# Cross-attention stage: ACT lays a whole ctx tile in one step, 4:4 dequantisation, earlier x loads

## The chip, the cores and the metric

The kernel runs on one core of a Trainium2 chip. Its time is the device time of one execution in microseconds (us). The engines are TensorE (PE; PEld is its weight load), VectorE (DVE), ScalarE (ACT), GpSimd (POOL) and SyncE (SP), which here issues nearly all DMAs.

## The reference

The inputs are `x` and `ctx`, both 4 x 1024 x 1024 in float32. Two gated blocks are added to `x`:

```
q8_x(v):   per row and block of 128: e4m3(v * 448/amax) * amax/448, amax >= 1e-4
q8_w(w):   per block of 128 x 128:   e4m3(w * 448/amax) * amax/448, amax >= 1e-6
x = x + tanh(g_xattn) * einsum('emk,enk->emn', q8_x(layernorm(x)), q8_w(ctx))
x = x + tanh(g_ffn)   * mixture_block(layernorm(x))
```

`mixture_block` scores every row with `w_router`, takes the best 128 of 1024 rows in each of 4 batches through attention and an MLP (4096 wide), and returns the other rows as they are. The change touches the first line alone.

## The kernel before

`gated_cross_attention` is the first stage. It goes through the 4096 rows of x in 32 tiles of 128 rows (t), 8 to a batch; ctx has 32 tiles of 128 rows as well (c), and 8 of them make the matrix that a batch of x is multiplied with. Each engine runs its own list of instructions, written as a loop over steps r from -14 to 33; one step works on several tiles at different stages, and semaphores tie the lists together. An engine goes through its list in order, so a wait holds everything behind it. Steps -14 to -4 prepare ctx tiles only; x begins at r = -3 (`FIRST_X`); PE multiplies tile r in step r, 0 to 31.

A ctx tile c is measured (DVE, c_amax, L311), and every four tiles the scales are made with two small PE turns (transposes). Then POOL multiplies it into units (L299), ACT takes its magnitude times 2^20 (`mag`, L504), and DVE rounds with two operations: L371 ("c_magic") and L375, which writes `c_q`. PE turns `c_q` into `ps_c` (`turn_ctx`, L531). ACT `lay`s it (L438): eight ACTIVATEs, one for each block of 128 columns, scale `ps_c` into the high half `w_hi`, eight more into the low half `w_lo`. PE may turn the next tile into `ps_c` only when the last `w_lo` of this one is written (`w_lo_ready`).

An x tile t is normalised by ACT from `x_ring` into `xq` (L477), with scales that POOL makes for four tiles at a time (`row_stats`, `nmr` L268). DVE finds its maxima (L350) and inverse scales (L354), POOL makes units (L276), ACT the magnitude (L469), DVE rounds (L391, L393). Then `xq` is multiplied by its scales again: blocks 0 to `ON_ACT` - 1 by ACT (L483), the rest by POOL (L294). PE turns it into `ps_t` (`turn_x`, L521); ACT copies it to `a_hi` (L450), and DVE makes `a_lo` = `ps_t` - `a_hi` (L367). PE multiplies `a_hi w_hi`, `a_hi w_lo` and `a_lo w_hi` for 8 blocks and two halves of 512 columns: 48 matmuls a tile (L597). The turns stand between them: that of ctx ahead of matmul 12, that of x ahead of matmul 28. DVE then writes `x1` (L360), ACT takes its squares (L459), POOL the row's statistics (L280 to L290), DVE its score (L385), and ACT makes the base of the output (L491).

`mag` is one buffer for both magnitudes, so each of them waits for the rounding that read the one before. Both magnitudes, the squares, both halves of a ctx tile, the normalising, five dequantised blocks, the base and `a_hi` all stand in ACT's list. DMAs are issued by SP in order: ctx tiles to `c_slot` (six places at first, among them `x_ring[2]` and `x_ring[3]`) and once more, for the measuring, to `c_ahead`; x tiles to `x_ring` and `x_ahead`.

Of the kernel before, what the change touches and what calls it, by code (L numbers as in the profile page):

```python
# [17 lines left out]
P = 128  # L18
# [54 lines left out]
def gated_cross_attention(nc, ctx, g):  # L73
# [12 lines left out]
    with ExitStack() as st:  # L86
# [62 lines left out]
        ON_ACT = 5  # L149
# [42 lines left out]
        with nc.Block() as block:  # L192
            @block.sync
            def _(sp):
# [9 lines left out]

                for c in range(RESIDENT):
                    load_ctx(c)
                load_ctx_ahead(RESIDENT)
                sp.dma_start(g_raw[:, 0:1], g.g_xattn.unsqueeze(0).broadcast_to([P, 1])).then_inc(S["gates_in"], 16)
# [3 lines left out]
                for r in range(FIRST, LAST_STEP + 1):  # L212
# [4 lines left out]
                    if is_tile(r + 3):  # L217
                        t = r + 3
                        if t >= XR:
                            sp.wait_ge(S["x1_ready"], t - XR + 1)  # L220
                        elif t >= 2:
                            sp.wait_ge(S["c_rounded"], t + 3)
                        sp.dma_start(x_ring[t % XR][:, :], x_rows[t * P:(t + 1) * P, :]).then_inc(x_in[t % XR], 16)
# [190 lines left out]
            def _(act):  # L414
# [15 lines left out]
                def lay(c, scale, out, ready):  # L430
                    w = c // NT
                    act.wait_ge(S["c_turned"], c + 1)
                    act.wait_ge(S["c_hi_scale"], c // GROUP + 1)
                    act.wait_ge(S["c_lo_scale"], c // GROUP + 1)
                    if w >= 2:
                        act.wait_ge(S["products"], (w - 1) * NT)
                    for k in range(KB):
                        last = act.activation(out[w % 2][:, k, (c % NT) * P:(c % NT + 1) * P], ps_c[:, k * P:(k + 1) * P], ACT.Copy, scale=of_tile(scale, c)[:, k:k + 1])  # L438
                    last.then_inc(S[ready], 1)

                for r in range(FIRST, LAST_STEP + 1):
# [3 lines left out]
                    if is_tile(r + 1):  # L445
                        t, i = r + 1, (r + 1) % 2
                        act.wait_ge(S["x_turned"], t + 1)
                        if t >= 2:
                            act.wait_ge(S["products"], t - 1)
                        act.activation(a_hi[i].rearrange("p k c -> p (k c)"), ps_t[:, :], ACT.Copy).then_inc(S["a_hi_ready"], 1)  # L450
                    if is_tile(r + 8):
                        lay(r + 8, c_slo, w_lo, "w_lo_ready")
# [7 lines left out]
                    tally(ranked_in(r)[:1])  # L460
                    if r < TILES:
                        keep_row(r + 1, 0)
                    if is_tile(r + 2):
# [5 lines left out]
                        act.activation(mag[:, :], xq[i][:, :], ACT.Abs, scale=ROUND).then_inc(S["x_magnitude"], 1)  # L469
                    tally(ranked_in(r)[1:2])  # L470
# [24 lines left out]
                    if is_tile(r + 9) and r >= FIRST_X:  # L495
                        lay(r + 9, c_shi, w_hi, "w_hi_ready")
                    if is_tile(r + 10):
                        c = r + 10
                        act.wait_ge(S["c_units"], c + 1)
                        if c:  # L500
                            act.wait_ge(S["c_rounded"], c)
                        if upto(r + 3):
                            act.wait_ge(S["x_rounded"], upto(r + 3))
                        act.activation(mag[:, :], c_slot(c)[:, :], ACT.Abs, scale=ROUND).then_inc(S["c_magnitude"], 1)  # L504
                    if is_tile(r + 9) and r < FIRST_X:
                        lay(r + 9, c_shi, w_hi, "w_hi_ready")

            @block.tensor
            def _(pe):
# [53 lines left out]
                for r in range(FIRST, LAST_STEP + 1):  # L563
# [14 lines left out]
                    for h in range(2):  # L578
# [4 lines left out]
                        for k in range(KB):  # L583
                            for left, right in ((a_hi, w_hi), (a_hi, w_lo), (a_lo, w_hi)):
                                if n == 2:
                                    turn_scales(r)
                                if n == 12:
                                    turn_ctx(r)
                                if n == 14:
                                    spread_scores(r, 0)  # L590
                                if n == 28:
# [1086 lines left out]
```

## Time and profile before

| | |
|---|---|
| three runs, us | 1537.69, 1536.84, 1530.94 (median 1536.84) |
| profiled execution, us | 1530.78, span 1529.1 |
| busy in the span | PE 89%, PEld 72%, DVE 63%, ACT 48%, POOL 42% |
| cross-attention stage | from the start to about 530 us |

The stage can be seen in the page's 40 slices of 38 us each: in slices 1 to 14 DVE and ACT are busy for seven to nine tenths, and afterwards they fall to half and less. From slice 24 on PE is busy throughout, with the projections and the MLP. A busy PE in the page is not PE at its peak, since the ends of matmuls are modelled; the distance between starts says more. The idle time that a row of the timeline shows in brackets is that of its engine just before it, with what ended it.

### The profile page before, as it was taken

To read this page: it belongs to the slowest core of one execution; us is meant where nothing else is said; L and a number is where in the kernel's file an instruction comes from. 1 tells how busy PE (TensorE), PEld (TensorE's weight loads), DVE (VectorE), ACT (ScalarE), POOL (GpSimd) and SP (SyncE) were. 2 spreads that over 40 slices of the span, in tenths; PEclk is the share of its full clock that TensorE was granted. 3 is DMA by queue.
4 is the path that set the end of the run, shared out by engine and by line. 5 is a ranking of instruction groups with operands and counts; after the bars stand their busy time and mean duration, and the time that the engine had idled before them with its cause. 6 is when DMAs were issued, how large, how long until landed. Compare 5 with 4: busy or idle time off the path is not lost. (4 is left out here: it accounts for less than half of the span.)

```text
span 1529.1 us, 19411 instructions
## 1 busy us (share of the span) xinstructions
PE 1353.5 (89%) x6486; PEld 1100.3 (72%) x6487; DVE 959.9 (63%) x1410; ACT 727.4 (48%) x1402; POOL 638.2 (42%) x436
## 2 busy tenths in 40 slices
PE   1299999999898638999999899999999999999997
PEld 0187777677777426777777778888888888888886
DVE  7889888887777667777777714445655165246412
ACT  5788888888767643444433432333322122122210
POOL 3356566566444332222222234343434343434342
PEclk9999999999999859999999999999999999999999
DMA  4656766665333232221111144333343433343331
GB/s 170 228 184 215 235 232 208 221 224 196 123 133 111 112 109 72 66 56 56 55 55 55 27 159 117 83 83 104 89 108 85 108 84 110 82 110 82 110 82 55
DMA packets 179711, 183.28 MB, mean 120 GB/s; under 512 B 6040, under 2 KB 153536, under 8 KB 179648
## 3 DMA queue, kind: packets, MB, share of 16 engines
q1 hardware_dynamic: 177344, 174.11, 36.7%
q0 software_dynamic: 2304, 8.39, 1.5%
q8 instruction: 32, 0.52, 0.1%
q14 instruction: 31, 0.25, 0.1%
HBM read 146.82 MB, written 35.65 MB: 119 GB/s over the span
## 5 line engine op out<-in xcount | busy, mean ns | idle before, releaser
L633 POOL TENSOR_TENSOR w_rest<-w_staged,w_top 128x2048 fp32r<-128x2048 f32 x72 | 331.9, 4609 | 578.8 <-ACT w_top L629 578.8
L629 ACT ACTIVATE w_top<-w_staged 128x2048 fp32r<-128x2048 f32 x72 | 137.7, 1913 | 232.8 <-PE ps_d L1533 124.0
L597 PE MATMUL ps_o<-w_hi,a_hi 128*128 128x512 f32 x512 | 206.0, 402 | 16.2 <-issue 16.2
L597 PE MATMUL ps_o<-w_lo,a_hi 128*128 128x512 f32 x512 | 204.5, 399 | 0.0
L597 PE MATMUL ps_o<-w_hi,a_lo 128*128 128x512 f32 x512 | 203.1, 397 | 0.0
L1506 DVE TENSOR_TENSOR o_lo<-act_t,o_hi 128x512 f32 x32 | 142.7, 4460 | 36.2 <-ACT o_hi L1450 36.2
L597 PEld LDWEIGHTS ps_o<-w_hi,a_hi 128*128 128x128 f32 x512 | 97.2, 190 | 43.8 <-issue 24.9
L597 PEld LDWEIGHTS ps_o<-w_hi,a_lo 128*128 128x128 f32 x512 | 97.3, 190 | 20.6
L1193 PE MATMUL ps_proj<-h_hi,w_top 128*128 128x512 f32 x256 | 105.7, 413 | 6.5 <-DVE w_rot L1115 5.8
L597 PEld LDWEIGHTS ps_o<-w_lo,a_hi 128*128 128x128 f32 x512 | 97.4, 190 | 18.0
L1513 DVE TENSOR_TENSOR x_t<-x_t,ps_d 128x512 f32 x32 | 22.0, 686 | 133.3 <-PE ps_d L1533 133.3
L1193 PE MATMUL ps_proj<-h_hi,w_rest 128*128 128x512 f32 x256 | 102.1, 399 | 0.0
L1193 PE MATMUL ps_proj<-h_lo,w_top 128*128 128x512 f32 x256 | 102.1, 399 | 0.0
L1533 PE MATMUL ps_a<-h_hi,w_top 128*128 128x512 f32 x256 | 100.0, 390 | 1.2 <-DVE h_lo L1482 1.2
L1533 PE MATMUL ps_b<-h_hi,w_top 128*128 128x512 f32 x256 | 99.8, 390 | 0.0
L1533 PE MATMUL ps_b<-h_hi,w_rest 128*128 128x512 f32 x256 | 99.8, 390 | 0.0
L1533 PE MATMUL ps_a<-h_hi,w_rest 128*128 128x512 f32 x256 | 99.8, 390 | 0.0
L1533 PE MATMUL ps_a<-h_lo,w_top 128*128 128x512 f32 x256 | 99.8, 390 | 0.0
L1533 PE MATMUL ps_d<-o_hi,w_rest 128*128 (+1 forms) x256 | 99.7, 390 | 0.0
L1533 PE MATMUL ps_d<-o_lo,w_top 128*128 (+1 forms) x256 | 99.7, 390 | 0.0
L1533 PE MATMUL ps_d<-o_hi,w_top 128*128 (+1 forms) x256 | 99.7, 390 | 0.0
L1533 PE MATMUL ps_b<-h_lo,w_top 128*128 128x512 f32 x256 | 99.7, 390 | 0.0
(288 smaller groups left out, 3085.8 us busy)
## 6 DMA issues: line engine op xcount, KB each, us to landing
x_ahead<-in_x_dram SPq DMA_DIRECT2D x32, 512.0 KB, 3.2
x_ring<-in_x_dram SPq DMA_DIRECT2D x32, 512.0 KB, 5.5
hidden_dram<-x SPq DMA_DIRECT2D x32, 512.0 KB, 4.1
out_dram<-x SPq DMA_DIRECT2D x32, 512.0 KB, 3.8
w_staged<-in_L_ffn_w_gate_dram SPq DMA_DIRECT2D x32, 512.0 KB, 4.2
w_staged<-in_L_ffn_w_up_dram SPq DMA_DIRECT2D x32, 512.0 KB, 5.5
w_staged<-in_L_ffn_w_down_dram SPq DMA_DIRECT2D x32, 512.0 KB, 4.5
c_ahead<-in_ctx_dram SPq DMA_DIRECT2D x26, 512.0 KB, 5.7
```

Of the source, the lines that this page charges most:

```text
L597: last = pe.matmul(ps_o[i][:, cols], left[i][:, k, :], right[w][:, k, cols], start=n % (3 * KB) == 0, stop=n % (3 * KB) == 3 * KB - 1)
L629: act.activation(self.hi[slot][:, :, :], self.staged[slot][:, :, :], ACT.Copy).then_inc(self.hi_ready, 1)
L633: pool.tensor_tensor(self.lo[slot][:, :, :], self.staged[slot][:, :, :], self.hi[slot][:, :, :].bitcast(F32), ALU.subtract).then_inc(self. ...
L1193: last = pe.matmul(out[:, :], left[:, k, cols], right[:, k, :], start=t == 0, stop=t == 3 * KB - 1)
L1506: dve.tensor_tensor(g.o_lo[:, at, :], act_t[:, :].unsqueeze(1), g.o_hi[:, at, :].bitcast(F32), ALU.subtract).then_inc(S["act_lo"], 1)
L1513: dve.tensor_tensor(here, here, ps_d[h][:, :].unsqueeze(1), ALU.add).then_inc(added[h], 1)
L1533: last = pe.matmul(out[:, :].unsqueeze(1), left[:, k, cols], part[:, bass.ds(at + k, 1), :], start=start and t == 0, stop=stop and t == 3 ...
```

## The change

- In ACT's step, `a_hi` of tile r + 1 is followed by the magnitude of ctx tile r + 9 (before: of r + 10, at the end of the step), by all eight `w_hi` of ctx tile r + 8 (before: of r + 9, at the end of the step), by the squares, four `w_lo` of r + 8, the magnitude of x, and the other four `w_lo`. `lay` gets a first and an end block for that; it tells `w_lo_ready` after the last.
- `ON_ACT` is 4, so ACT dequantises four blocks of x and POOL four (before: five and three).
- PE turns ctx ahead of matmul 20 (before 12) and x ahead of matmul 30 (before 28).
- SP issues the first two x tiles right behind the first seven ctx loads; before, they came one at r = -3 and one at r = -2.

```diff
--- before.py
+++ after.py
@@ -146,7 +146,7 @@
 
         FIRST, LAST_STEP = -14, TILES + 1
         FIRST_X = -3
-        ON_ACT = 5
+        ON_ACT = 4
 
         def c_slot(c):
             return (*c_in, *x1, x_ring[2], x_ring[3])[c] if c < RESIDENT else c_in[c % 2]
@@ -202,9 +202,18 @@
                         sp.wait_ge(S["c_amaxed"], c)
                     sp.dma_start(c_ahead[:, :], ctx_rows[c * P:(c + 1) * P, :]).then_inc(S["c_ahead_in"], 16)
 
+                def load_x(t):
+                    if t >= XR:
+                        sp.wait_ge(S["x1_ready"], t - XR + 1)
+                    elif t >= 2:
+                        sp.wait_ge(S["c_rounded"], t + 3)
+                    sp.dma_start(x_ring[t % XR][:, :], x_rows[t * P:(t + 1) * P, :]).then_inc(x_in[t % XR], 16)
+
                 for c in range(RESIDENT):
                     load_ctx(c)
                 load_ctx_ahead(RESIDENT)
+                for t in range(2):
+                    load_x(t)
                 sp.dma_start(g_raw[:, 0:1], g.g_xattn.unsqueeze(0).broadcast_to([P, 1])).then_inc(S["gates_in"], 16)
                 sp.dma_start(g_raw[:, 1:2], g.g_ffn.unsqueeze(0).broadcast_to([P, 1])).then_inc(S["gates_in"], 16)
                 sp.dma_start(wr_all[:, :], g.w_router.unsqueeze(0).broadcast_to([P, D])).then_inc(S["wr_in"], 16)
@@ -214,13 +223,8 @@
                         rows = slice((r - 1) * P, r * P)
                         sp.wait_ge(S["x1_ready"], r)
                         sp.dma_start(g.hidden[rows, :], x1[(r - 1) % 2][:, :]).then_inc(S["x1_stored"], 16)
-                    if is_tile(r + 3):
-                        t = r + 3
-                        if t >= XR:
-                            sp.wait_ge(S["x1_ready"], t - XR + 1)
-                        elif t >= 2:
-                            sp.wait_ge(S["c_rounded"], t + 3)
-                        sp.dma_start(x_ring[t % XR][:, :], x_rows[t * P:(t + 1) * P, :]).then_inc(x_in[t % XR], 16)
+                    if is_tile(r + 3) and r + 3 >= 2:
+                        load_x(r + 3)
                     if RESIDENT <= r + 11 < TILES:
                         load_ctx(r + 11)
                     if is_tile(r + 8):
@@ -427,16 +431,17 @@
                             act.wait_ge(S["compared"], (b - 1) * NT)
                         act.activation(score_rows[b][:, h * T // 2:(h + 1) * T // 2], ps_row[:, :], ACT.Copy).then_inc(S["row_copied"], 1)
 
-                def lay(c, scale, out, ready):
+                def lay(c, scale, out, ready, first=0, end=KB):
                     w = c // NT
                     act.wait_ge(S["c_turned"], c + 1)
                     act.wait_ge(S["c_hi_scale"], c // GROUP + 1)
                     act.wait_ge(S["c_lo_scale"], c // GROUP + 1)
                     if w >= 2:
                         act.wait_ge(S["products"], (w - 1) * NT)
-                    for k in range(KB):
+                    for k in range(first, end):
                         last = act.activation(out[w % 2][:, k, (c % NT) * P:(c % NT + 1) * P], ps_c[:, k * P:(k + 1) * P], ACT.Copy, scale=of_tile(scale, c)[:, k:k + 1])
-                    last.then_inc(S[ready], 1)
+                    if end == KB:
+                        last.then_inc(S[ready], 1)
 
                 for r in range(FIRST, LAST_STEP + 1):
                     if r == FIRST_X - 1:
@@ -448,8 +453,16 @@
                         if t >= 2:
                             act.wait_ge(S["products"], t - 1)
                         act.activation(a_hi[i].rearrange("p k c -> p (k c)"), ps_t[:, :], ACT.Copy).then_inc(S["a_hi_ready"], 1)
+                    if is_tile(r + 9):
+                        c = r + 9
+                        act.wait_ge(S["c_units"], c + 1)
+                        if c:
+                            act.wait_ge(S["c_rounded"], c)
+                        if upto(r + 2):
+                            act.wait_ge(S["x_rounded"], upto(r + 2))
+                        act.activation(mag[:, :], c_slot(c)[:, :], ACT.Abs, scale=ROUND).then_inc(S["c_magnitude"], 1)
                     if is_tile(r + 8):
-                        lay(r + 8, c_slo, w_lo, "w_lo_ready")
+                        lay(r + 8, c_shi, w_hi, "w_hi_ready")
                     tally(ranked_in(r - 1)[2:])
                     if is_tile(r - 1):
                         t, i = r - 1, (r - 1) % 2
@@ -458,6 +471,8 @@
                             act.wait_ge(S["scored"], t)
                         act.activation(junk[:, :], x1[i][:, :], ACT.Square, bias=facts_of(NEG_MEAN, t), accum_out=facts_of(SQUARES, t)).then_inc(S["x1_squares"], 1)
                     tally(ranked_in(r)[:1])
+                    if is_tile(r + 8):
+                        lay(r + 8, c_slo, w_lo, "w_lo_ready", end=KB // 2)
                     if r < TILES:
                         keep_row(r + 1, 0)
                     if is_tile(r + 2):
@@ -467,6 +482,8 @@
                             act.wait_ge(S["x_rounded"], r + 2)
                         act.wait_ge(S["c_rounded"], upto(r + 10))
                         act.activation(mag[:, :], xq[i][:, :], ACT.Abs, scale=ROUND).then_inc(S["x_magnitude"], 1)
+                    if is_tile(r + 8):
+                        lay(r + 8, c_slo, w_lo, "w_lo_ready", first=KB // 2)
                     tally(ranked_in(r)[1:2])
                     if is_tile(r + 3):
                         t, i, n = r + 3, (r + 3) % 2, (r + 3) // GROUP
@@ -492,18 +509,6 @@
                     if r >= TILES:
                         keep_row(r + 1, 0)
                     keep_row(r + 1, 1)
-                    if is_tile(r + 9) and r >= FIRST_X:
-                        lay(r + 9, c_shi, w_hi, "w_hi_ready")
-                    if is_tile(r + 10):
-                        c = r + 10
-                        act.wait_ge(S["c_units"], c + 1)
-                        if c:
-                            act.wait_ge(S["c_rounded"], c)
-                        if upto(r + 3):
-                            act.wait_ge(S["x_rounded"], upto(r + 3))
-                        act.activation(mag[:, :], c_slot(c)[:, :], ACT.Abs, scale=ROUND).then_inc(S["c_magnitude"], 1)
-                    if is_tile(r + 9) and r < FIRST_X:
-                        lay(r + 9, c_shi, w_hi, "w_hi_ready")
 
             @block.tensor
             def _(pe):
@@ -584,11 +589,11 @@
                             for left, right in ((a_hi, w_hi), (a_hi, w_lo), (a_lo, w_hi)):
                                 if n == 2:
                                     turn_scales(r)
-                                if n == 12:
-                                    turn_ctx(r)
                                 if n == 14:
                                     spread_scores(r, 0)
-                                if n == 28:
+                                if n == 20:
+                                    turn_ctx(r)
+                                if n == 30:
                                     turn_x(r)
                                 if n == 34:
                                     spread_scores(r, 1)
```

ACT, one step of the steady state, before (`junk` is the squares, `x_1` an `x1`):

```order
L450 ACTIVATE a_hi<-ps_t 128x1024
L438 ACTIVATE w_lo<-ps_c,c_slo 128x128 x8
L459 ACTIVATE junk,token_facts<-x_1,token_facts 128x1024
L469 ACTIVATE mag<-xq 128x1024
L477 ACTIVATE xq<-x_ring,nmr,rstd 128x1024
L483 ACTIVATE xq<-xq,x_scale 128x128 x5
L491 ACTIVATE x_1<-x_1,e_all 128x1024
L438 ACTIVATE w_hi<-ps_c,c_shi 128x128 x8
L504 ACTIVATE mag<-shared_row 128x1024
```

and the same step now:

```order
L455 ACTIVATE a_hi<-ps_t 128x1024
L463 ACTIVATE mag<-c_in 128x1024
L442 ACTIVATE w_hi<-ps_c,c_shi 128x128 x8
L472 ACTIVATE junk,token_facts<-x_1,token_facts 128x1024
L442 ACTIVATE w_lo<-ps_c,c_slo 128x128 x4
L484 ACTIVATE mag<-xq 128x1024
L442 ACTIVATE w_lo<-ps_c,c_slo 128x128 x4
L494 ACTIVATE xq<-x_ring,nmr,rstd 128x1024
L500 ACTIVATE xq<-xq,x_scale 128x128 x4
L508 ACTIVATE x_1<-x_1,e_all 128x1024
```

The magnitude of ctx and `w_hi` moved from ahead of `a_hi` to behind it, and the low half is in two pieces around the magnitude of x.

SP, from the last of the first seven ctx loads on, before:

```order
L203 DMA c_ahead<-in_ctx_dram 128x1024
L208 DMA g_raw<-in_g_xattn_dram 128x1
L209 DMA g_raw<-in_g_ffn_dram 128x1
L210 DMA wr_all<-in_L_ffn_w_router_dram 128x1024
L230 DMA x_ahead<-in_x_dram 128x1024
L203 DMA c_ahead<-in_ctx_dram 128x1024
L230 DMA x_ahead<-in_x_dram 128x1024
```

and now:

```order
L203 DMA c_ahead<-in_ctx_dram 128x1024
L210 DMA x_ring<-in_x_dram 128x1024 x2
L217 DMA g_raw<-in_g_xattn_dram 128x1
L218 DMA g_raw<-in_g_ffn_dram 128x1
L219 DMA wr_all<-in_L_ffn_w_router_dram 128x1024
L234 DMA x_ahead<-in_x_dram 128x1024
L203 DMA c_ahead<-in_ctx_dram 128x1024
```

Two x tiles go ahead of the gates, the router's weights and `x_ahead`.

## Rows read from the trace of the kernel before

**Rows 1.** stretch: us, busy us (instructions) of PE, PEld, DVE, ACT, POOL; clock, DMA, GB/s

```profile
113.53:338.88 225.35, 208.11 (x1036) 161.11 (x1035) 201.13 (x283) 192.95 (x449) 140.68 (x160) 1.00 0.65 225
```

**Rows 2.** waits in that stretch: who waited for whom, us in total, times, longest

```profile
DVE a_lo L367 <- ACT a_hi L450: 22.1, 17, 1.5
ACT xq L483 <- DVE xq L393: 19.9, 16, 1.8
...
ACT mag L469 <- DVE c_q L375: 9.2, 16, 0.6
```

**Rows 3.** timeline, DVE, one step, one late row: start, us, instruction [idle before, releaser]

```profile
268.56 1.23 DVE L367 TENSOR_TENSOR a_lo<-ps_t,a_hi 128x1024 fp32r<-128x1024 f32 x1 [1.53 <-ACT a_hi L450]
269.70 1.22 DVE L371 SCALAR_TENSOR_TENSOR shared_row<-mag,shared_row 128x1024 f32<-128x1024 f32 x1
270.95 1.23 DVE L375 SCALAR_TENSOR_TENSOR c_q<-mag,shared_row 128x1024 bf16<-128x1024 f32 x1
...
273.38 1.23 DVE L391 SCALAR_TENSOR_TENSOR xq<-mag,xq 128x1024 f32<-128x1024 f32 x1
274.64 1.23 DVE L393 SCALAR_TENSOR_TENSOR xq<-mag,xq 128x1024 f32<-128x1024 f32 x1
...
282.54 1.23 DVE L367 TENSOR_TENSOR a_lo<-ps_t,a_hi 128x1024 fp32r<-128x1024 f32 x1 [1.01 <-ACT a_hi L450]
...
395.21 1.22 DVE L367 TENSOR_TENSOR a_lo<-ps_t,a_hi 128x1024 fp32r<-128x1024 f32 x1 [2.40 <-ACT a_hi L450]
```

**Rows 4.** timeline, ACT, the same step

```profile
270.38 1.25 ACT L459 ACTIVATE junk<-x,token_facts 128x1024 bf16<-128x1024 f32 x1
...
272.29 1.06 ACT L469 ACTIVATE mag<-xq 128x1024 f32<-128x1024 f32 x1 [0.57 <-DVE c_q L375]
...
275.90 1.57 ACT L483 ACTIVATE xq<-xq,x_scale 128x128 f32<-128x128 f32 x5 [1.42 <-DVE xq L393]
277.38 1.23 ACT L491 ACTIVATE x<-x,e_all 128x1024 f32<-128x1024 f32 x1
278.51 2.13 ACT L438 ACTIVATE w_hi<-ps_c,c_shi 128x128 fp32r<-128x128 bf16 x8
280.51 1.09 ACT L504 ACTIVATE mag<-c_in 128x1024 f32<-128x1024 f32 x1
281.46 1.05 ACT L450 ACTIVATE a_hi<-ps_t 128x1024 fp32r<-128x1024 f32 x1
282.36 2.21 ACT L438 ACTIVATE w_lo<-ps_c,c_slo 128x128 fp32r<-128x128 bf16 x8
```

**Rows 5.** timeline, PE: turns of ctx in early steps, a turn of x

```profile
92.54 0.62 PE L531 MATMUL ps_c<-ident_b,c_q 128*128 128x128 bf16 x8
...
104.88 0.62 PE L531 MATMUL ps_c<-ident_b,c_q 128*128 128x128 bf16 x8
...
277.53 1.09 PE L521 MATMUL ps_t<-ident,xq 128*128 128x128 f32 x8 [0.45 <-ACT xq L483]
```

**Rows 6.** timeline, POOL, the same step

```profile
276.02 0.83 POOL L294 TENSOR_TENSOR xq<-xq,x_scale 128x384 f32<-128x384 f32 x1
...
279.91 1.90 POOL L276 TENSOR_TENSOR xq<-xq,x_inv 128x1024 f32<-128x1024 f32 x1 [1.21 <-DVE x_inv L354]
```

**Rows 7.** waits from 408 to 530 us

```profile
PE ps_t L521 <- ACT xq L483: 11.3, 5, 2.6
```

**Rows 8.** timeline, POOL and ACT, the first x tile

```profile
53.89 0.20 POOL L268 TENSOR_TENSOR nmr<-neg_mean,rstd 128x4 f32<-128x4 f32 x1
...
57.36 1.24 ACT L477 ACTIVATE xq<-x_ring,nmr,rstd 128x1024 f32<-128x1024 f32 x1 [3.97 <-DMA x_ring<-in_x_dram]
...
72.74 1.05 ACT L450 ACTIVATE a_hi<-ps_t 128x1024 fp32r<-128x1024 f32 x1
```

**Rows 9.** timeline, POOL and DVE side by side in the opening

```profile
44.13 2.82 POOL L299 TENSOR_TENSOR shared_row<-shared_row,c_inv 128x1024 f32<-128x1024 f32 x1 [5.26 <-DMA shared_row<-in_ctx_dram]
...
45.23 2.80 DVE L375 SCALAR_TENSOR_TENSOR c_q<-mag,x_ring 128x1024 bf16<-128x1024 f32 x1
```

## The prediction

> **What bounds the kernel now.** I read the page first (PE 89% busy, the long tail of the span one unbroken row of matmuls), then the table of stretches, the waits of the stretch that the diff touches, and the timeline of one step in it. All edits lie in the cross-attention stage, which takes the first 530 of 1529 us; what follows starts when it ends and is not changed.
>
> The stage runs 32 tiles. The stretch from 113.53 to 338.88 [rows 1] begins with one a_lo (L367) and ends at the start of the sixteenth after it, so a step takes 225.35 / 16 = 14.08 us, and no engine is full: DVE is busy 201 us of 225, ACT 193 [rows 1]. The waits say why: DVE sits idle for a_hi 22.1 us in 17 waits, ACT for the rounding of x 19.9 us in 16, ACT for c_q 9.2 us in 16 [rows 2]. ACT and DVE wait for each other, once or twice in every step. That is one chain, and it closes on itself [rows 3, 4]. From start to start: a_lo to c_magic (L371) 1.14, to c_q (L375) 1.25, then ACT's mag of x 1.34 later, DVE's magic 1.09, its rounding 1.26, ACT's dequantising 1.26, base (L491) 1.48, w_hi 1.13, mag of ctx 2.00, a_hi 0.95, and DVE's next a_lo 1.08. The sum is 13.98 us, which is the distance of the two a_lo, 268.56 to 282.54. So two ACT jobs that the next a_lo has no need of, w_hi (2.00) and mag of ctx (0.95), and base (1.13), stand on the loop only because a_hi is queued behind them.
>
> **The change part by part.**
>
> *The high half first.* a_hi now comes right behind base, and mag of ctx, w_hi, Square and four of the eight w_lo follow it, while DVE does a_lo, c_magic and c_q. The loop that was 13.98 becomes: a_lo to the dequantising 7.34 as before, four blocks instead of five (1.57 busy for five [rows 4], so 1.27 for four), 0.06 until PE turns x (275.90 + 1.57 = 277.47 to 277.53), 1.09 for the turn [rows 5], an estimated 0.05 to a_hi, 1.08 to a_lo: 10.9 us. It no longer decides. What is late next:
> - DVE itself. The waits for a_hi are gone at best, which leaves (225.35 - 21.6) / 16 = 12.73 us of its own work a step (22.1 less the 0.5 before the first a_lo).
> - PE. In the first steps, where nothing stopped it, PE turned one ctx tile at 92.54 and the next at 104.88 [rows 5]: 12.34 us a step.
> - ACT: the same jobs as before without its two waits and one block, 14.08 - (19.9 + 9.2) / 16 - 0.30 = 12.0 us.
> - The new loop through the low half: a_hi 0.90, mag of ctx 0.95, w_hi 2.00, Square 1.34 (270.38 to 272.29 less the wait of 0.57), four w_lo 1.1 (half of 2.21), mag of x 1.06, four w_lo 1.1, then PE's turn of ctx 0.62, ten matmuls 2.2 (each (12.34 - 0.62 - 1.09) / 48 = 0.22), turn of x 1.09: 12.4 us [rows 4, 5]. PE may not overwrite ps_c before the last w_lo, so the turn of ctx moved from matmul 12 to 20 has that much more time, and needs it.
> So 12.73 is the floor. Mag of x must be ready when DVE has done c_magic, c_q and the score, 4.82 after a_lo; by the ACT list it can start 6.3 after a_hi, and a_hi is then about 2.65 before a_lo (1.57 of it slack): 3.7 after a_lo, just when c_q ends. So it hides, with about 0.1 to spare; every fourth step POOL's row statistics come ahead of its x units (1.90 us [rows 6]) and push them into c_magic, an estimated 0.3. I take 12.9 for the step. Ends: 12.73 (no wait is left) and 13.5 (half of the gain eaten by such waits). 16 steps x (14.08 - 12.9) = 18.9 us (21.6 to 9).
>
> *The last four ctx steps* (338.88 to 395.21, 14.08 each): DVE no longer measures ctx and waits 2.40 for a_hi [rows 3], so PE's 12.34 and the loop of 12.4 bound. I take 12.5: 4 x 1.58 = 6.3 us (7 to 2).
>
> *Dequantisation 4:4.* ACT loses one block, 0.30 us. POOL's part grows from 384 columns (0.83) to 512; with 1.90 for 1024 [rows 6] a straight line gives 1.04, starting 0.12 after ACT's: done before ACT's 1.27. It also delays POOL's ctx units behind it by 0.2. They then end 10.4 after a_lo (7.34 + 0.12 + 1.04 + 1.90), and ACT asks for them behind the next a_hi, at 9.8 + 0.90 = 10.7: free, and 0.2 a step if that cover is gone.
>
> *The turn of x at matmul 30.* On the steps of the fourth batch, where score rows are spread, PE stands at that turn five times, 11.3 us in all [rows 7]. Two more matmuls ahead of the wait (2 x 0.22) and the shorter dequantising (0.30) are worth 0.74 each: 3.5 us. Ends 0 and 4.5 (with a little from the step that leads into them).
>
> *The first two x tiles.* Before, ACT stood 3.97 us for the x_ring tile until 57.36, though its scales were ready at 54.09 [rows 8]. The tile, now issued right behind the first ctx tiles, is there; its bytes queue behind the seven ctx tiles that are needed first. So 3.2 us at that place, and the transfers of ctx beside it no longer share with x_ring. The ctx tile whose mag stood behind this x goes first too. Between this place and the first matmul there is again an ACT-DVE chain, so it may give back 2 or win 1. From the first matmul on PE is full for two steps [rows 5], before as after; the third already falls to DVE's bound. Together 5 us (2.5 to 6.5).
>
> *Sum*: 18.9 + 6.3 + 3.5 + 5 = 33.7 us of the profiled execution's 1530.8 (span 1529.1 and 1.7 around it): 1497. That execution lies at the lowest of the three runs, 6 below their median; the runs shown do not say which level the next ones take, so I add half: 1500.
>
> **The rule that speaks against it.** DVE and POOL got in each other's way in the opening: a c_q took 2.80 us instead of 1.23, beside a POOL multiplication that took 2.82 instead of 1.90; DVE ran on when POOL had ended [rows 3, 6, 9]. In the steady step the two are kept apart by the very idle time that the change removes: POOL's x units ended at 281.81 (279.91 + 1.90), 1.87 before the c_magic that comes 1.14 after the a_lo at 282.54. Without an idle time of up to 1.53 [rows 3] this distance is some 0.35. The Trainium skill ("SBUF — State Buffer", section "SBUF: two separate sides") says that a VectorE operation with two SBUF inputs and a GpSimd operation that reads SBUF hold a shared pair of ports as an exclusive lock, the other one blocked fully. By that rule the trace agrees, and moving a block to POOL beside a full DVE would add to the step whatever overlaps. What that would come to is worked out below, from the two rows, as two rivals.
>
> **The rivals.**
> - *The low-half loop binds* (17%): it is only 0.3 under DVE's work, and splitting a job of ACT and breaking PE's row of matmuls at other places may cost more than the rows show. For it: PE stands at the turn of x already (0.45 before 277.53). Against it: its turn of ctx has no wait [rows 5]. At 13.4 a step 20 x 0.68 + 5 + 2 = 20.6 us: 1510, with the half 1513.
> - *Ports, one block a step* (5%, no change): c_q's excess of 1.57 once a step makes 14.3; 20 x 0.22 lost, 8.5 won outside: 1526.7, with the half 1530. For it: [rows 9]. Against it: in the steady step the same instructions run at their short durations [rows 3, 6].
> - *Ports, two blocks a step* (4%, slower): POOL late by one rounding is late again for c_magic, and ACT's mag of ctx behind POOL's units. 12.73 + 2 x 1.57 = 15.9 a step; 20 x 1.8 - 8.5 = 27 us slower: 1558, with the half 1561. It decides from 1.8 us of blocking a step on (12.73 + 1.8 = 14.08 + 8.5 / 20).
> - *DVE full* (74%): the forecast, its own range 1490 to 1507.
>
> **How the numbers follow.** About 0.5% (8 us) is what a measurement of this kernel can tell from no change. The forecast and the first rival are faster by more: 0.91. Same 0.05, slower 0.04. The range takes in the ends: all the high ends give 21.6 + 7 + 4.5 + 6.5 = 39.6, so 1491 without the half; the first rival reaches 1513, and the six us between runs lie inside. 1490 to 1515.
>
> **What would show it.** Right: a_lo to a_lo 12.7 to 13.0 between the third and the nineteenth tile; the wait of DVE for a_hi near zero, ACT's wait for the rounding gone or turned into a wait for PE's turn; no wait for x_ring at the first x; the first a_hi near 69 instead of 72.74 [rows 8]. Wrong: c_magic or c_q above 1.3 us (ports); PE standing before the turn of ctx (low half); steps still near 14. Wrong in the head: the first a_hi after 71.

## The result, and the profile after

The changed kernel takes 1498.46 us, the median of four runs (1495.84 to 1500.49), the kernel before beside it 1535.62 us (1530.94 to 1537.69). The ratio is 0.9761, 95% interval 0.9732 to 0.979: 2.4% faster, and within 2 us of the forecast of 1500. The profiled execution has a span of 1495.7 us against 1529.1, 33.4 us less; the sum in the prediction came to 33.7.

The table gives for every kernel of this study the times that carry the argument: when a_lo of tile 3 begins (the head), the sixteen steps from there to a_lo of tile 19, the four steps to tile 23, the eight steps to tile 31, when that last a_lo begins, and the median of the timed runs. All but the last column is from the profiled execution, in us. The medians come from four sets of runs; beside them the kernel before took 1535.62 (changed), 1535.19 (late_x, turns_12_28, no_split, five_blocks), 1532.74 (early_x_alone, dve_more, no_pow, stats_later) and 1534.79 (the other four), so medians of different sets can be off against each other by 1 to 3 us.

| kernel | a_lo(3) | 16 steps | 4 steps | 8 steps | a_lo(31) | median |
|---|---|---|---|---|---|---|
| before | 113.53 | 225.35 | 56.33 | 109.21 | 504.42 | 1535.62 |
| changed | 108.81 | 205.54 | 49.95 | 105.68 | 469.98 | 1498.46 |
| changed_again | 109.05 | 205.02 | 49.96 | 105.69 | 469.72 | 1499.11 |
| late_x | 112.53 | 205.37 | 49.92 | 105.70 | 473.52 | 1502.30 |
| early_x_alone | 111.18 | 225.35 | 56.34 | 109.17 | 502.04 | 1530.50 |
| turns_12_28 | 110.29 | 218.65 | 52.99 | 109.96 | 491.89 | 1520.06 |
| no_split | 112.24 | 214.38 | 52.90 | 106.53 | 486.05 | 1512.39 |
| five_blocks | 109.22 | 206.45 | 49.88 | 109.50 | 475.05 | 1502.61 |
| dve_more | 111.89 | 211.15 | 50.30 | 105.37 | 478.71 | 1504.89 |
| before_dve_more | 115.36 | 225.97 | 56.37 | 109.17 | 506.87 | 1535.85 |
| no_pow | 109.14 | 203.06 | 49.14 | 105.67 | 467.01 | 1494.82 |
| stats_later | 109.86 | 204.37 | 49.00 | 105.77 | 469.00 | 1496.67 |
| load_first | 109.68 | 204.25 | 49.93 | 105.68 | 469.54 | 1496.25 |
| load_first_stats_later | 109.39 | 202.34 | 48.97 | 105.85 | 466.55 | 1494.76 |

From a_lo(31) to the end of the span the fourteen traces lie between 1024.6 and 1027.3 us, in no order: what follows the stage is unchanged but for that scatter. So a_lo(31), 34.44 us earlier, is the sharper measure of the change.

The stretch of sixteen steps in the changed kernel, as a row of the table of stretches (its form as in [rows 1]):

```profile
108.81:314.35 205.54, 202.48 (x1034) 161.77 (x1033) 200.27 (x284) 189.88 (x434) 150.39 (x161) 1.00 0.71 246
```

Almost the same number of matmuls and nearly the same busy times now fill 205.54 us instead of 225.35: PE stands idle for 3 us of them and DVE for 5. The waits of that stretch, to be held against [rows 2]:

```profile
ACT xq L494 <- DMA x_ring<-in_x_dram: 5.0, 7, 1.4
ACT xq L500 <- DVE xq L397: 4.8, 10, 0.8
...
DVE xq L395 <- ACT mag L484: 2.5, 5, 0.6
ACT mag L484 <- DVE c_q L379: 2.2, 6, 0.4
ACT junk L472 <- POOL token_facts L284: 1.8, 2, 0.9
...
PE ps_c L536 <- ACT w_lo L442: 1.4, 2, 0.7
```

DVE's 22.1 us for a_hi are gone without a row left; ACT's 19.9 us for the rounding are 4.8, its 9.2 for c_q 2.2. The first row, ACT's wait for the transfer of the x tile, was 3.2 us in eight steps before, where ACT stood for the rounding right behind it.

A step in which nothing is late, on DVE (start, length, line, operation; some rows are left out, and neither they nor these carry an idle time):

```profile
198.62 1.22 DVE L371 TENSOR_TENSOR a_lo<-ps_t,a_hi 128x1024 fp32r<-128x1024 f32 x1
199.76 1.21 DVE L375 SCALAR_TENSOR_TENSOR shared_row<-mag,shared_row 128x1024 f32<-128x1024 f32 x1
201.01 1.23 DVE L379 SCALAR_TENSOR_TENSOR c_q<-mag,shared_row 128x1024 bf16<-128x1024 f32 x1
...
204.70 1.23 DVE L397 SCALAR_TENSOR_TENSOR xq<-mag,xq 128x1024 f32<-128x1024 f32 x1
...
209.80 1.25 DVE L364 SCALAR_TENSOR_TENSOR x<-ps_o,gates,x_ring 128x1024 f32<-128x1024 f32 x1
...
210.98 0.27 DVE L319 TENSOR_REDUCE c_top<-ps_row 32x1 f32<-32x128 f32 x1
211.29 0.14 DVE L321 TENSOR_SCALAR c_scale<-c_top 32x1 f32<-32x1 f32 x1
211.36 1.20 DVE L371 TENSOR_TENSOR a_lo<-ps_t,a_hi 128x1024 fp32r<-128x1024 f32 x1
```

Back to back from 198.62 to 210.98, where the next a_lo would stand if two small operations on the scales' maximum did not come first: 12.36 us, and 12.74 with them. Compare [rows 3], where the same list had a hole ahead of a_lo. The step behind this one has four more small operations on the scales, after c_q, and takes 12.74 as well.

### The profile page after: what moved, and what is told of

It reads as the page before. It is cut to its first block and busy times, and to the rows that moved or that the text cites. A ratio compares the mean times of both kernels' runs of the same rounds, so it can differ in the third digit from the quotient of the medians.

```text
span 1495.7 us, 19427 instructions
## 1 busy us (share of the span) xinstructions
PE 1348.0 (90%) x6486; PEld 1103.0 (74%) x6487; DVE 960.8 (64%) x1410; ACT 720.3 (48%) x1370; POOL 650.3 (43%) x436
## 5 line engine op out<-in xcount | busy, mean ns | idle before, releaser
L602 PE MATMUL ps_o<-w_lo,a_hi 128*128 128x512 f32 x512 | 200.7, 392 | 0.0
```

Of the source, the lines that this page charges most:

```text
L602: last = pe.matmul(ps_o[i][:, cols], left[i][:, k, :], right[w][:, k, cols], start=n % (3 * KB) == 0, stop=n % (3 * KB) == 3 * KB - 1)
```

## The experiments

**late_x, early_x_alone: what the two early tiles are worth.** The first puts the loads of the changed kernel back, the second adds them to the kernel before.

```diff
late_x, against the changed kernel
-                for t in range(2):
-                    load_x(t)
-                    if is_tile(r + 3) and r + 3 >= 2:
+                    if is_tile(r + 3):
                         load_x(r + 3)
early_x_alone, against the kernel before
                 load_ctx_ahead(RESIDENT)
+                for t in range(2):
+                    sp.dma_start(x_ring[t % XR][:, :], x_rows[...]).then_inc(x_in[t % XR], 16)
...
-                    if is_tile(r + 3):
+                    if is_tile(r + 3) and r + 3 >= 2:
```

> The changed kernel with the first two x tiles loaded where they were before (behind the ctx tile of their step), all else as changed. My theory, that the head's part of the gain is the wait of ACT for the first x tile: that wait of 3 to 4 us is back in the head, the first a_hi falls near 72.5 instead of 69.0, the third a_lo 3 to 5 us later than 108.8, and the time is 3 to 5 us above the changed kernel's (about 1502); the steps stay at 12.85. Rival, that the order of ACT alone shortens the head and the x tile would be hidden now: within 1 us of the changed kernel.

> The kernel before with the first two x tiles loaded behind the first ctx tiles, and nothing else of the change. My theory: ACT's wait of 3.97 us for the first x tile goes, the first a_hi comes 2.5 to 4 us earlier than 72.74, the steps stay at 14.08, and the time is 2.5 to 4.5 us below the kernel before. Rival, that the ctx tiles now arrive later and the chain of ACT and DVE in the head takes the gain back: within 1 us. Second rival, that the early x matters only together with the new order: within 1 us as well, but with the first x normalised at 54 and ACT waiting later in the head.

The first x normalised, on ACT, in the changed kernel, in late_x and in early_x_alone (the bracket is the idle time ahead of the row and what ended it):

```profile
54.19 1.24 ACT L494 ACTIVATE xq<-x_ring,nmr,rstd 128x1024 f32<-128x1024 f32 x1 [0.61 <-POOL nmr L272]
...
62.06 1.06 ACT L484 ACTIVATE mag<-xq 128x1024 f32<-128x1024 f32 x1 [1.94 <-DVE c_q L379]
...
69.01 1.02 ACT L455 ACTIVATE a_hi<-ps_t 128x1024 fp32r<-128x1024 f32 x1 [2.06 <-PE ps_t L526]
```
```profile
57.33 1.24 ACT L492 ACTIVATE xq<-x_ring,nmr,rstd 128x1024 f32<-128x1024 f32 x1 [3.48 <-DMA x_ring<-in_x_dram]
...
64.67 1.06 ACT L482 ACTIVATE mag<-xq 128x1024 f32<-128x1024 f32 x1 [2.06 <-DVE c_q L377]
...
71.61 1.02 ACT L453 ACTIVATE a_hi<-ps_t 128x1024 fp32r<-128x1024 f32 x1 [2.06 <-PE ps_t L524]
```
```profile
54.19 1.24 ACT L479 ACTIVATE xq<-x_ring,nmr,rstd 128x1024 f32<-128x1024 f32 x1 [0.78 <-POOL nmr L270]
...
70.31 1.05 ACT L452 ACTIVATE a_hi<-ps_t 128x1024 fp32r<-128x1024 f32 x1
```

In late_x the wait of 3.48 us is back, a_lo(3) is 3.72 later and the steps after it do not move; its median is 3 to 4 us above the changed kernel's, though the two timed ratios to before, 0.9781 (0.9758 to 0.9804) and 0.9761, do not separate them by themselves. Its first a_hi comes at 71.61, not near 72.5: ACT is 3.14 later at the first x and 2.60 at the first a_hi. The rival that the order hides the tile has fallen. Alone, in the kernel before, the tiles bring a_lo(3) forward by 2.35, a little less than I had expected; the timed ratio is 0.9982 (0.9966 to 0.9997). The order without the tiles gives 113.53 - 112.53 = 1.0. Together they give 4.7 (4.5 in the second profile). The 1.4 over their sum is little more than the scatter of that head: in the kernels that share it, a_lo(3) lies between 108.81 and 109.86, so the early tiles are worth 2.7 to 3.7 us in the new order.

**turns_12_28: how near is the loop through the low half?**

```diff
-                                if n == 20:
+                                if n == 12:
                                     turn_ctx(r)
-                                if n == 30:
+                                if n == 28:
                                     turn_x(r)
```

> The changed kernel with PE's turns at matmul 12 (ctx) and 28 (x) instead of 20 and 30. My theory, that the loop through the low half (a_hi, mag, w_hi, Square, eight w_lo with mag of x between them, turn of ctx, the matmuls up to the turn of x, turn of x) is only 0.3 under DVE's work: with sixteen matmuls between the turns in the place of ten it is 12.4 + 6 x 0.22 = 13.7 us, the step goes from 12.85 to about 13.7, PE stands before the turn of ctx for the last w_lo in every step, and the time is 15 to 20 us above the changed kernel's, about 1515. Rival, that DVE is so much the longer that the places of the turns don't matter in the regular steps: 0 to 3 us above, from the steps of the fourth batch alone.

Waits of its sixteen steps (110.29 to 328.94):

```profile
ACT a_hi L455 <- PE ps_t L526: 21.5, 16, 1.5
...
PE ps_c L536 <- ACT w_lo L442: 16.8, 16, 1.1
```

The step is 218.65 / 16 = 13.67, against 13.7 from the sum, and PE stands before the turn of ctx for the last w_lo in all sixteen. From one a_hi to the next it is 13.55 to 13.58 in twelve of the sixteen and some 13.95 in the other four, so the loop itself is 0.1 shorter than the sum said. The whole is 21.9 us up to a_lo(31), over the 15 to 20: the eight steps behind it lose 4.3 as well, which I had left out. Taken back by six matmuls (1.33), the loop is 12.25 in the changed kernel, 0.1 under DVE's 12.36; with the steps that are longer in either it is 12.3 on average, 0.3 under DVE's 12.63 (worked out below). So the two turns are not decoration: without them less than two fifths of the gain in these twenty steps are left (6.7 of 19.8 us and 3.3 of 6.4).

**no_split: all eight w_lo ahead of the mag of x.**

```diff
                     if is_tile(r + 8):
-                        lay(r + 8, c_slo, w_lo, "w_lo_ready", end=KB // 2)
+                        lay(r + 8, c_slo, w_lo, "w_lo_ready")
...
-                    if is_tile(r + 8):
-                        lay(r + 8, c_slo, w_lo, "w_lo_ready", first=KB // 2)
```

> The changed kernel with all eight w_lo of a ctx tile in one go ahead of the mag of x, instead of four before and four behind it. My theory, that laying the tile in one go needs the split because mag of x would otherwise stand behind 1.1 us more of ACT: from one a_hi to the next then 0.90 + 0.95 + 2.00 + 1.34 + 2.2 to the mag of x, and 1.09 + 1.26 + 1.26 + 1.27 + 0.06 + 1.09 + 0.05 back to a_hi, 13.5 us a step; DVE waits for the mag of x in every step; 0.6 x 16 + 1 x 4 = 14 us above the changed kernel's, 8 to 16. Rival, that it is the place of a_hi alone that gives the gain: within 2 us of the changed kernel.

```profile
ACT xq L492 <- DMA x_ring<-in_x_dram: 14.3, 15, 1.6
...
DVE xq L395 <- ACT mag L484: 11.3, 12, 1.6
...
ACT xq L498 <- DVE xq L397: 7.5, 12, 1.4
```

The step is 13.40 against 13.5, with DVE's magic waiting for the mag of x in twelve of sixteen and not in every one; the timed median is 13 to 14 us above the changed kernel's. The regular step is 13.19, 0.3 under the sum, and the mean comes near it through longer steps, two of 14.75 among them (of the kind shown further below, with POOL late). ACT's wait for x_ring is the largest row here, but in twelve steps ACT stands behind it for DVE's rounding all the same (the last row). Moving a_hi forward is not enough: what is put behind it must be short enough not to close another loop.

**five_blocks: is the 4:4 split part of it?**

```diff
-        ON_ACT = 4
+        ON_ACT = 5
```

> The changed kernel with the dequantisation split 5:3 between ACT and POOL as before. My theory: the regular steps are bound by DVE and do not move (12.85), the five steps of the fourth batch at which PE waits for the dequantised x lose 0.3 each, so 1 to 2 us above the changed kernel's. Rival one, that the loops through ACT decide the step: 0.3 x 20 + 1.5 = 7 us above. Rival two, that the larger part on POOL beside a full DVE costs more by the ports than it gives ACT: 1 to 5 us below.

The sixteen steps lose 0.9 us and the four behind them nothing, so the first rival falls and the second too (it is not faster). But the eight steps of the fourth batch lose 3.8, not 1.5, and the timed median is 3.5 to 4.2 above the changed kernel's two, not 1 to 2. The five waits for the dequantised x did grow as expected, from 7.0 to 8.4 us in sum:

```profile
PE ps_t L526 <- ACT xq L500: 8.4, 5, 2.1
```

The step that leads into them lost 0.5, and the largest part stands in one step of 18.02 instead of 16.12. Its turn of x, and the granted clock around it (PEclk is the column after the five engines):

```profile
416.96 1.58 PE L526 MATMUL ps_t<-ident,xq 128*128 128x128 f32 x8 [2.10 <-ACT xq L500]
```
```profile
core 0: us, PE busy (x) PEld busy (x) DVE busy (x) ACT busy (x) POOL busy (x), PEclk, DMA share, GB/s
...
414.00:418.00 4.00, 1.90 (x11) 1.42 (x10) 3.90 (x7) 3.62 (x7) 1.87 (x2) 0.93 0.00 0
418.00:422.00 4.00, 4.00 (x16) 3.31 (x15) 0.05 (x2) 0.97 (x3) 1.00 (x2) 0.65 0.79 281
422.00:426.00 4.00, 4.00 (x19) 3.28 (x18) 3.29 (x8) 3.81 (x8) 1.01 (x3) 1.00 0.30 117
```

The eight transposes took 1.58 us where they take 1.09, and the clock was granted at 0.65 on average over the next 4 us, part of it at the lower of its two levels, after PE had stood 2.10 us. By the column PEclk that is 4 x 0.07 + 4 x 0.35 = 1.7 us of full clock, an estimate, and about what this step lost beyond its 0.3. A wait of that size has not always done so: the same trace has a second one of 2.10, and the kernel before three of 2.55, with the clock at 1.00 behind each. So this part of the 3.8 does not show what the split is worth.

**dve_more, before_dve_more: the same operation on top, in either kernel.**

```diff
...
+                        dve.bn_stats(bn[q % 2][:, 12:18], x_ahead[:, 0:D // 2])
                         for h in range(2):
                             dve.bn_stats(bn[q % 2][:, 6 * h:6 * h + 6], ...)
```

> The changed kernel with one more bn_stats of 128x512 (0.64 us) in each DVE step, whose result nobody reads. My theory, that DVE's own work is the bound of the steps now: 16 steps x 0.6 = 10 us above the changed kernel, and up to 2 more from the head; the step is 13.4 to 13.5. Rival, that another engine or loop binds and DVE has slack in the step: 0 to 3 us above.

> The kernel before with the same extra bn_stats of 128x512 (0.64 us) in each DVE step. My theory: before, DVE had 22.1 us of waits for a_hi in seventeen steps and the extra operation stands outside the loop of 13.98 us, so the step stays at 14.08 and the time is 0 to 2 us above the kernel before. Rival, that DVE's work was on the path before as well: 8 to 12 us above.

(`bn` is made wider for the extra result.) In the kernel before it costs 0.6 us over sixteen steps (14.12 instead of 14.08), and the timed ratio is 1.0009 (0.9991 to 1.0026); DVE's wait for a_hi has paid for most of it:

```profile
DVE a_lo L367 <- ACT a_hi L451: 14.6, 17, 1.4
```

That is 14.6 where [rows 2] have 22.1. In the changed kernel a step without other trouble goes from 12.36 to 12.95, the whole of the operation, and the timed median rises by 6 (in the trace a_lo(31) comes 8.7 later, 3.1 of it from the head, where I had put up to 2). So DVE's own work is the length of such a step now and was not before. Over the sixteen, though, it is 5.6 us and not the 10 expected: 16 x 0.59 = 9.4 were put in and 3.8 came back. Some of those steps were held by something else, which the next three kernels name.

**no_pow, stats_later, load_first: what is left above DVE's work.** In the traces of the changed kernel, sixteen steps of 12.36 would be 197.8; the small operations on the scales of ctx add 0.38 in eight of them (in four ahead of a_lo, in four behind c_q), and the scores of a finished batch 0.68 in two (128x8, 0.64 and 0.71 us busy): 202.2, or 12.63 a step. The kernel has 205.5. The 3.4 above DVE's list stand in five steps: 13.79 and 13.73 where the list is 12.74, 13.48 and 13.19 where it is 13.04, 13.13 where it is 12.36. One of the first two (13.79), on POOL, DVE and ACT:

```profile
144.51 1.00 POOL L269 TENSOR_TENSOR rstd<-ve,const_all 128x4 f32<-128x4 f32 x1
...
145.81 1.90 POOL L280 TENSOR_TENSOR xq<-xq,x_inv 128x1024 f32<-128x1024 f32 x1
147.67 1.17 POOL L284 TENSOR_TENSOR token_facts<-e_all,const_all 128x1 f32<-128x1 f32 x1
```
```profile
144.96 0.20 DVE L358 RECIPROCAL x_inv<-x_scale 128x8 f32<-128x8 f32 x1
...
147.40 1.40 DVE L375 SCALAR_TENSOR_TENSOR shared_row<-mag,shared_row 128x1024 f32<-128x1024 f32 x1
...
152.13 1.23 DVE L395 SCALAR_TENSOR_TENSOR xq<-mag,xq 128x1024 f32<-128x1024 f32 x1 [0.61 <-ACT mag L484]
```
```profile
148.88 1.15 ACT L472 ACTIVATE junk<-x,token_facts 128x1024 bf16<-128x1024 f32 x1 [0.88 <-POOL token_facts L284]
```

x_inv is there at 145.16; POOL, at its row statistics, takes up the x units only at 145.81 and ends at 147.71, in the first third of a microsecond of c_magic. c_magic then takes 1.40 instead of 1.21 (0.19 more, where both ran side by side for 0.31), and POOL's negative mean, an operation on 128x1 that takes 0.19 in other steps, ends only when c_magic ends. Square waits 0.88 for it, and DVE's magic, three jobs on, 0.61 for the mag. These rows agree with what the Trainium skill ("SBUF — State Buffer", section "SBUF: two separate sides") says of the lock between a VectorE operation with two SBUF inputs and GpSimd: one of the two stands fully blocked.

Two other steps of the sixteen have the same row statistics and take their 12.74 and 12.73 all the same. In them the scores of a finished batch delay x_inv, and POOL is through its row statistics by then: ahead of the step shown first its x units begin at 197.61, right behind x_inv (197.52), and end at 199.51, before the c_magic at 199.76.

```diff
no_pow
-                    pool.tensor_tensor(rstd[i][:, :], ve[i][:, :], of_group(half_neg), ALU.pow)...
+                    pool.tensor_tensor(rstd[i][:, :], ve[i][:, :], of_group(one), ALU.mult)...
stats_later (POOL)
+                    if r == FIRST_X:
+                        row_stats(GROUP - 1)
...
                         pool.tensor_tensor(facts_of(NEG_MEAN, t), ...).then_inc(S["x1_mean"], 1)
+                    if r > FIRST_X and closes_group(r + 6):
+                        row_stats(r + 6)
+                    if is_tile(r - 1):
                         pool.wait_ge(S["x1_squares"], r)
...
-                    if closes_group(r + 7):
-                        row_stats(r + 7)
load_first (SP)
+                    if is_tile(r + 3) and r + 3 >= 2:
+                        load_x(r + 3)
                     if is_tile(r - 1):
                         ...
                         sp.dma_start(g.hidden[rows, :], x1[(r - 1) % 2][:, :]).then_inc(S["x1_stored"], 16)
-                    if is_tile(r + 3) and r + 3 >= 2:
-                        load_x(r + 3)
```

> The changed kernel with POOL's power of the row statistics of x replaced by a multiplication by one, so x is scaled by its variance instead of its inverse square root (the values of the output are other ones). My theory, that every fourth step is longer because POOL's row statistics stand ahead of its x units: 1.00 becomes 0.20, the x units of that step no longer run into c_magic, that step falls from 13.8 to about 13.0, and five such steps give 3 to 5 us below the changed kernel. Rival, that the fourth step is longer by the turns of the scales and DVE's own five extra operations: 0 to 1 us below.

> The changed kernel with POOL's row statistics of x moved from the end of the step that closes a group of four to the next step, behind the x units and the negative mean of x1 (the first group stays where it was). My theory, that only their place ahead of the x units costs: every fourth step falls from 13.8 to about 12.9, the x units start at once when the inverse scale is there, and the time is 3 to 5 us below the changed kernel, about 1494. Rival, that the four small operations now run beside DVE's c_magic, c_q and score and are held up or hold DVE up there: x_norm waits for them, and the time is the same or up to 5 us above.

> The changed kernel with the load of the x tile issued ahead of the store of x1 to hidden, instead of behind it. My theory, that the shorter step has uncovered the landing of x_ring (ACT waits for it 5.0 us in seven of sixteen steps, and 2.40 at the start of the fourth batch): the tile lands about 0.5 to 1.5 us earlier, these waits go, and with them the steps of 13.1 to 13.5; 2 to 5 us below the changed kernel. Rival, that these waits stand beside DVE's own work and cost nothing: within 1 us. Second rival, that the store to hidden now lands late for base: 1 to 3 us above.

> The changed kernel with both: x tile loaded ahead of the store to hidden, and POOL's row statistics behind the x units of the next step. My theory, that the late row statistics and the late x tile are the two things that keep the sixteen steps 6.3 us above 12 x 12.36 + 4 x 12.74 = 199.3: together 4 to 6 us below the changed kernel, about 1493, the sixteen steps at 200 to 202. Rival, that one stands behind the other: no more than the better of the two alone.

> The changed kernel itself once more, beside the others on the same chip. If the differences of 1 to 4 us between the experiments are real, it lies at 1498 to 1499 again, the sixteen steps at 205 to 206, with ACT's waits for x_ring at 4 to 6 us; if they are the scatter of the transfers, the sixteen steps move by more than 1 us.

no_pow ends 3.0 us earlier at a_lo(31), the low edge of what was expected; its long steps of 13.8 are gone (12.74 and 12.87 in the trace; in the four steps behind the sixteen one of 13.35 becomes 12.54). That makes three steps, where I had counted five. stats_later alone gains 1.0 there, not 3 to 5: the long steps shrink (12.78 and 12.79), but ACT's waits for x_ring go on, in eleven of the sixteen steps of its trace and once for 1.81 us (seven and ten steps in the two traces of the changed kernel), and a_lo(3) happens to be 1.05 later, within the scatter of the head. Its ratio to before, 0.976 (0.974 to 0.9781), cannot be told from the changed kernel's. load_first takes the other one away: the transfers of the sixteen steps, by issue to landing, in the changed kernel and with both edits:

```profile
hidden_dram<-x SPq DMA_DIRECT2D x17, 512.0 KB, 4.9
x_ring<-in_x_dram SPq DMA_DIRECT2D x17, 512.0 KB, 5.8
```
```profile
x_ring<-in_x_dram SPq DMA_DIRECT2D x17, 512.0 KB, 5.2
hidden_dram<-x SPq DMA_DIRECT2D x17, 512.0 KB, 6.1
```

The x tile lands 0.6 us sooner after its issue, the store 1.2 later, and nobody waits for the store. ACT's waits for x_ring fall to 0.6 us in two of the sixteen steps with load_first, and to one of 0.36 with both. With load_first the steps of 13.48, 13.13 and 13.19 are 13.04, 12.36 and 13.04, which is DVE's list; the two with row statistics keep 13.79 and 13.78. In the sixteen steps load_first alone saves 1.3 us, stats_later alone 1.2, both together 3.2 (205.54 to 202.34; I had put 200 to 202), where two traces of the changed kernel differ by 0.5. So neither stands behind the other. The 202.34 are DVE's list of 202.2, and no wait of DVE stands among that kernel's waits; my 200 to 202 came from a list that had the small operations in four steps and no scores. Up to a_lo(31) load_first alone brings 0.4 us, its head being 0.9 later, and 2.9 in the timed median against changed_again; I had put 2 to 5. The changed kernel once more has 205.02 us and 5.6 us of waits for x_ring, as expected. Up to a_lo(31) both together bring 3.4 us, under the 4 to 6 expected; in the timed medians 4.4. These are 1494.76 with both edits and 1499.11 for the changed kernel, ratios to before 0.974 (0.9723 to 0.9757) and 0.9769 (0.9753 to 0.9786). The intervals overlap by a hair, but every one of the five runs with both (1493.73 to 1496.03) lies below every one of the changed kernel's beside it (1496.4 to 1499.91). So load_first_stats_later is the best of those that compute the reference, by some 0.3% over the changed kernel.

## Why the prediction held, and where its steps missed

- *The loop through the high half* (13.98) was what set the step: with a_hi first, DVE's wait for it is gone, in row and time. The step came out at 12.85 against 12.9, 19.8 us against 18.9. No run puts a_hi alone back in its old place; that this was the link rests on the rows and on the extra DVE operation, which costs 0.6 us in the sixteen steps before and 5.6 now. The sign "12.7 to 13.0" holds for the mean: the single steps are five of 12.35 to 12.37, six of 12.73 or 12.74, and five of 13.13 to 13.79.
- *The floor of 12.73 was mis-sized, and so was what stands on it.* I had taken DVE's work as the old step less its waits. DVE's list without a hole is 202.2 / 16 = 12.63. Above it I allowed 0.17 a step; it is 3.4 / 16 = 0.21. The floor was 0.10 too high and the allowance 0.04 too low, and the parts of the allowance were others. My 0.3 for every fourth step is 1.0 in two of four and nothing in the other two, and c_magic is the smaller part of it: that is 0.19 and 0.12 longer, while POOL's negative mean, Square and the mag of x behind it are late. The other 1.4 us are the wait for x_ring, which I had not looked for; it was there before (3.2 us in eight steps), in front of ACT's longer wait for the rounding, and came on the path when that went.
- *The mag of x* does hide behind c_q where POOL is not late. The slack of 1.57 in that place is 12.73 - 10.9 = 1.83 by the terms beside it, which gives 3.4 after a_lo instead of 3.7; behind the a_lo at 211.36 ACT was ready after 3.33 and waited for c_q:

```profile
215.07 1.06 ACT L484 ACTIVATE mag<-xq 128x1024 f32<-128x1024 f32 x1 [0.38 <-DVE c_q L379]
```

- *The low-half loop*, given 17%, was placed right (12.4; 12.25 in a regular step and 12.3 on average by turns_12_28) and did not bind, with 0.1 us to spare in a regular step and 0.3 on average.
- *Ports, one or two blocks a step*: in a step like the one shown above c_magic and c_q take their 1.21 and 1.23. c_magic is held up in the long steps (1.40 and 1.33, and 2.06 in the one of 13.35 behind the sixteen), above the 1.3 that I had named as the sign of ports, so that rival is there in three steps of twenty. It is held up once in the head, where it stood beside POOL's x units (DVE, then POOL):

```profile
57.91 2.81 DVE L375 SCALAR_TENSOR_TENSOR c_in<-mag,c_in 128x1024 f32<-128x1024 f32 x1
```
```profile
57.73 1.90 POOL L280 TENSOR_TENSOR xq<-xq,x_inv 128x1024 f32<-128x1024 f32 x1 [1.79 <-DVE x_inv L358]
```
- *The last four ctx steps*: 6.4 us against 6.3, in part by luck. Three of them took 12.02, 12.23 and 12.36, under the 12.5 I took, and one 13.35, which stats_later and no_pow bring to 12.42 and 12.54: the row statistics again, and not PE or the loop.
- *The turn of x and the 4:4 split*: 3.5 us against 3.5 for the eight steps. PE's wait there fell to 7.0 us from 11.3 [rows 7], in five turns as before:

```profile
PE ps_t L526 <- ACT xq L500: 7.0, 5, 1.8
```

  Four turns fell by 0.69 to 0.75, as the 0.74 said, the first by 1.45. Both terms show by themselves: the five waits are 8.4 us with five blocks (0.3 a turn) and 9.2 in turns_12_28 (0.44 a turn). The 4.3 are more than the 3.5 of the steps; one step even got longer (15.80 against 15.49), with a new wait of PE in it, 0.46 for w_lo.
- *The head*: 4.7 us against 5; the first a_hi at 69.01 against "near 69". The part of the x tiles is 2.7 to 3.7, against 3.2.
- *The sum*: up to a_lo(31) the change brings 34.4 us against 33.7; that the whole span came within 0.3 of the sum is luck, since what follows took 1.1 longer in this trace.

## What to carry to other kernels

When two engines wait for each other once a step, follow the waits until they close on themselves, add up the starts, and ask of every job on that loop whether the next link needs it; a job that doesn't belongs behind the link. Then work out the loop that the moved jobs close themselves, since a step of 14.08 became 12.85 only with the split and the later turns, and 13.4 or 13.7 without. When the step shortens, look at the transfers that had just been landing in time: a change of their order cost nothing here and gave back the 1.4 us that had come uncovered in the sixteen steps.

## What the runs showed of the hardware

Two transfers of 512 KB issued 0.4 us apart (0.8 in one step) swap their places when their issue is swapped: in the median the first took 4.9 and 5.2 us to land, the second 5.8 and 6.1. A POOL operation on 128x1 can take 1.17 us instead of 0.19 beside DVE's operations with two SBUF inputs, and then ends with the DVE operation. And a stand of 2.1 us on PE was once followed by the lower clock, and its next eight transposes took half as long again, while a second stand of 2.1 in the same trace and stands of 2.55 in the kernel before were not.
